# The retention gate as one ScalarE function, and the last three stages' row loops written out

### What does this kernel compute?

```python
ret = jnp.einsum('bhij,bhjd->bhid', scores, v)
mean = ret.mean(axis=(2, 3), keepdims=True)
var = ret.var(axis=(2, 3), keepdims=True)
ret = (ret - mean) / jnp.sqrt(var + EPS)
ret = ret * gn_weight[None, :, None, None] + gn_bias[None, :, None, None]
y = ret.transpose(0, 2, 1, 3).reshape(b, s, HIDDEN)
g = x @ wg.T
mish = g * jnp.tanh(jax.nn.softplus(g))
return mish * y @ wo.T
```

### What does the change do?

The gate was copied from PSUM, clipped at 30 by VectorE, put through exponential, logarithm of one plus it, and tanh on ScalarE, and multiplied by the copy on VectorE. It becomes one ScalarE activation with the function Mish from PSUM to the gate's tile. Five signals go. The waits on the gate product ahead of the head output's scaling go too, since the tile `retT` no longer holds the gate in between. The loops over rows in the last three stages and the store loop become Python loops, so that each row has its own instructions and constant semaphore values. Two small scratch tiles grow, since each written-out use takes its own column.

```diff
-            def exp_gate(p, i):
-
+            def gate(p, i):
                 act.wait_ge(g_psum.sem, g_psum.at(i, p + 1))
-                activation(mish[:, p, :], rb.bank(("g", p))[:], ACT.Copy, g_ready)
-                th = retT[:, p, :]
-                act.wait_ge(g_cut.sem, g_cut.at(i, p + 1))
-                activation(th, th, ACT.Exp, exp_ready)
-
-            def tanh_gate(p, i):
-
-                th = retT[:, p, :]
-                act.wait_ge(exp_ready.sem, exp_ready.at(i, p + 1))
-                activation(th, th, ACT.Ln, sp_ready, bias=one_t[:, 0:1])
-                act.wait_ge(sp_ready.sem, sp_ready.at(i, p + 1))
-                activation(th, th, ACT.Tanh, tanh_ready)
+                activation(mish[:, p, :], rb.bank(("g", p))[:], ACT.Mish, g_ready)
...
                     if p + 1 == PAIRS:
-                        exp_gate(p, i)
+                        gate(p, i)
                     copy_scores(p, i)
                     if p + 1 < PAIRS:
-                        exp_gate(p, i)
-                    tanh_gate(p, i)
+                        gate(p, i)
...
-            def cut_gate(p, i):
-
-                dve.wait_ge(g_ready.sem, g_ready.at(i, p + 1))
-                nc.vector.tensor_scalar(retT[:, p, :], mish[:, p, :], 30.0, None, ALU.min).then_inc(g_cut.sem, 1)
-
-            def gate(p, i):
-
-                dve.wait_ge(tanh_ready.sem, tanh_ready.at(i, p + 1))
-                tensor_tensor(mish[:, p, :], mish[:, p, :], retT[:, p, :], ALU.mult, gate_ready)
-
             def gated(p, i):
...
-                dve.wait_ge(gate_ready.sem, gate_ready.at(i, p + 1))
+                dve.wait_ge(g_ready.sem, g_ready.at(i, p + 1))
                 tensor_tensor(retT[:, p, :], retT[:, p, :], mish[:, p, :], ALU.mult, y_ready)
...
-                    if p + 1 == PAIRS:
-                        cut_gate(p, i)
                     if p:
                         head_sums(p - 1, i)
-                    if p + 1 < PAIRS:
-                        cut_gate(p, i)
                     if p:
                         gated(p - 1, i)
                     if p == 0:
                         layer_norm(norm, following, after=None if norm is NB else NB)
-                    gate(p, i)
                     dve.wait_ge(ret_psum.sem, ret_psum.at(i, p + 1))
-
-                    dve.wait_ge(gate_ready.sem, gate_ready.at(i, p + 1))
-
...
-                with pe.Fori(0, B - 1) as i:
+                for i in range(B - 1):
                     unit_transposes(norm, 1, i)
...
-            with pe.Fori(0, B - 1) as i:
+            for i in range(B - 1):
                 heads(i)
```

More of the change, by code:

```diff
@@ L138, in hybrid_block @@
         var_shift = sb("var_shift", [P, TT])
-        scratch = sb("scratch", [P, 96])
-        scratch_act = sb("scratch_act", [P, 9])
+        scratch = sb("scratch", [P, 256])
+        scratch_act = sb("scratch_act", [P, 17])
         wabs = sb("wabs", [P, 1])
@@ L302, in hybrid_block @@
         g_ready = signal("g_ready", CC)
[L303 to L307, removed]
         sc_psum = signal("sc_psum", NHB * TT)
@@ L387, in rows_of @@
         def rows_of(dram, i):
-            return dram[bass.ds(i, 1)].rearrange("b (t p) h -> p (b t) h", p=P)
+            return dram[i:i + 1].rearrange("b (t p) h -> p (b t) h", p=P)
         def raise_signals(engine, places):
@@ L437, in _ @@
                 sp.wait_ge(raw_loaded, 16 * (m + 1))
-            with sp.Fori(0, B) as i:
+            for i in range(B):
                 sp.wait_ge(NF2.x_added.sem, NF2.x_added.at(i, TT))
-                sp.dma_start(rows_of(out, i), x[:, bass.ds(i * TT, TT), :]).then_inc(x_stored, 16)
+                sp.dma_start(rows_of(out, i), x[:, i * TT:(i + 1) * TT, :]).then_inc(x_stored, 16)
             sp.wait_ge(x_stored, 16 * B)
@@ L819, in _ @@
             act.wait_ge(head_start, 3)
-            nc.scalar.activation(scratch_act[:, 8:9], eps_t[:], ACT.Copy)
+            nc.scalar.activation(scratch_act[:, 16:17], eps_t[:], ACT.Copy)
             act.wait_ge(x_half_loaded, 16)
             act.wait_ge(x_loaded, 16)
-            act_spots = iter(range(8))
+            act_spots = iter(range(16))
             def normalise(norm, i, after=None):
@@ L842, in normalise @@
                 for tt in range(TT):
-                    activation(xh[:, tt, :], x[:, bass.ds(i * TT + tt, 1), :].rearrange("p a h -> p (a h)"), ACT.Identity, norm.xh_ready,
+                    activation(xh[:, tt, :], x[:, i * TT + tt, :], ACT.Identity, norm.xh_ready,
                                scale=sc[:, 2, tt:tt + 1], bias=sc[:, 3, tt:tt + 1])
@@ L1010, in ffn @@
                 unit(norm, 0, 0)
-                with act.Fori(0, B - 1) as i:
+                for i in range(B - 1):
                     unit(norm, 1, i)
@@ L1077, in _ @@
         def _(dve):
-            spots = iter(range(96))
+            spots = iter(range(256))
             def wait_apart(sem, value):
@@ L1133, in layer_norm @@
                         dve.wait_ge(x_loaded, 16)
-                    nc.vector.bn_stats(stats[:, tt, :], x[:, bass.ds(i * TT + tt, 1), :].rearrange("p a h -> p (a h)")).then_inc(norm.stats_step.sem, 1)
+                    nc.vector.bn_stats(stats[:, tt, :], x[:, i * TT + tt, :]).then_inc(norm.stats_step.sem, 1)
                 wait_apart(norm.stats_step.sem, norm.stats_step.at(i, TT))
@@ L1141, in add_to_x @@
                     dve.wait_ge(norm.out_psum.sem, norm.out_psum.at(i, tt + 1))
-                    row = x[:, bass.ds(i * TT + tt, 1), :].rearrange("p a h -> p (a h)")
+                    row = x[:, i * TT + tt, :]
                     tensor_tensor(row, banks.bank(("out", tt))[:], row, ALU.add, norm.x_added)
@@ L1315, in normalise @@
                 for tt in range(TT):
-                    nc.vector.tensor_scalar(xh[:, tt, :], x[:, bass.ds(i * TT + tt, 1), :].rearrange("p a h -> p (a h)"),
+                    nc.vector.tensor_scalar(xh[:, tt, :], x[:, i * TT + tt, :],
                                             sc[:, 2, tt:tt + 1], sc[:, 3, tt:tt + 1], ALU.mult, ALU.add).then_inc(norm.xh_ready.sem, 1)
@@ L1324, in ffn @@
                 layer_norm(norm, 1)
-                with dve.Fori(0, B - 2) as i:
+                for i in range(B - 2):
                     normalise(norm, i + 1)
@@ L1450, in _ @@
             dve.wait_ge(b_loaded, 16 * (1 + len(CB)))
-            with dve.Fori(0, B - 1) as i:
+            for i in range(B - 1):
                 heads(i, NB, i + 1)
@@ L1583, in ffn @@
                 unit(norm, 0, 0)
-                with pool.Fori(0, B - 1) as i:
+                for i in range(B - 1):
                     ln_scales(norm, i + 1)
```

### What did one profiled run look like?

How to read it: one execution, slowest core, us unless ns; L and a number is a source line. 1 busy time by engine, 2 the same in 40 slices (tenths; PEclk the granted TensorE clock), 3 DMA queues, 4 the chain that set the end, 5 groups by cost and what they waited for, 6 DMA issues and landing times.

```text
span 906.7 us, 10054 instructions
## 1 busy us (share of the span) xinstructions
PE 795.2 (88%) x3026; PEld 432.6 (48%) x3026; DVE 640.8 (71%) x1023; ACT 371.8 (41%) x632; POOL 479.8 (53%) x609
## 2 busy tenths in 40 slices
PE   4989988898989997566897998999899989998997
PEld 2334333332433332122585755576557655765476
DVE  3567999999899999986578366436643564366574
ACT  3343234242515142123563157316731573167464
POOL 3556779677856784553364164317421742174363
PEclk9999999999999999578898999999999999999999
DMA  9102000000000000000341000000000000000013
GB/s 320 76 14 79 1 0 1 1 0 1 0 1 0 1 1 0 1 1 0 112 173 47 1 1 1 0 0 0 0 0 0 0 0 1 0 1 1 0 47 139
DMA packets 10263, 23.15 MB, mean 26 GB/s; under 512 B 2930, under 2 KB 3954, under 8 KB 9204
## 3 DMA queue, kind: packets, MB, share of 16 engines
q1 hardware_dynamic: 10228, 22.72, 7.0%
HBM read 18.53 MB, written 4.19 MB: 25 GB/s over the span
## 4 chain that ended last, share of the span: by engine, by line
PE 46%; DVE 27%; issue 13%; ACT 9%; POOL 4%; DVEq 0%; POOLq 0%; ACTq 0%
DVE St L1192 8%; PE bank L778 5%; DVE bank L1088 5%; PE bank L536 5%; PE bank L491 5%; PE bank L493 5%; PE bank L492 5%; DVE xm L1091 4%; PE bank L517 3%; PE bank L688 3%; PE bank L689 2%; PE bank L600 2%; ACT L805 2%; ACT retT L805 2%; PE bank L506 2%
## 5 line engine op out<-in xcount | busy, mean ns | idle before, releaser
L1470 POOL TENSOR_TENSOR St<-St,rT 128x512 f32<-128x512 f32 x128 | 157.7, 1234 | 99.9 <-DVE St L1192 99.9
L1192 DVE TENSOR_TENSOR_SCAN St<-dT,bank 128x512 f32<-128x512 f32 x128 | 155.3, 1213 | 1.9
L1470 POOL TENSOR_TENSOR AT<-AT,c_causal 128x128 f32<-128x128 f32 x128 | 64.8, 530 | 131.2 <-ACT AT L805 129.4
L1470 POOL TENSOR_TENSOR xm<-xm,xnT 128x512 f32<-128x512 f32 x80 | 96.7, 1222 | 24.5 <-DVE xm L1091 24.5
L1088 DVE TENSOR_TENSOR bank<-bank,kT 128x512 f32<-128x512 f32 x128 | 86.3, 674 | 0.0
L562 PE MATMUL bank<-loT,sel_row 128*128 128x512 f32 x96 | 53.7, 600 | 34.2 <-DVE St L1192 34.2
L805 ACT ACTIVATE AT<-bank,c_shrink 128x512 f32<-128x512 f32 (+3 forms) x128 | 55.7, 540 | 38.2 <-PE bank L755 38.2
L1088 DVE TENSOR_TENSOR x<-bank,x 128x512 f32<-128x512 f32 (+1 forms) x64 | 42.9, 683 | 36.1 <-PE bank L778 13.3
L1091 DVE SCALAR_TENSOR_TENSOR xm<-bank,vecs,delta 128x512 f32<-128x512 f32 x80 | 55.6, 742 | 9.5 <-PE bank L506 9.3
L805 ACT ACT_TABLE_LOAD x48 | 61.6, 1283 | 0.9
L1470 POOL TENSOR_TENSOR loT<-AT,hiT 128x512 fp32r<-128x512 f32 x32 | 44.4, 1393 | 29.1 <-ACT hiT L805 29.1
(11 more groups left out here) (167 smaller groups left out, 1739.6 us busy)
## 6 DMA issues: line engine op xcount, KB each, us to landing
out<-x SPq DMA_DIRECT2D x4, 1024.0 KB, 4.3
x<-x_in SPq DMA_DIRECT2D x1, 2048.0 KB, 9.2
w_wx<-w_in_wx SPq DMA_DIRECT2D x1, 1280.0 KB, 8.6
x<-x_in SPq DMA_DIRECT2D x2, 512.0 KB, 3.7
x<-x_in SPq DMA_DIRECT2D x1, 1024.0 KB, 7.1
x<-w_in_wq SPq DMA_DIRECT2D x1, 1024.0 KB, 9.0
mish<-w_in_q_b SPq DMA_DIRECT2D x1, 1024.0 KB, 4.8
retT<-w_in_k_b SPq DMA_DIRECT2D x1, 1024.0 KB, 4.9
```

Of the source, the lines that this page charges most:

```text
L1192: nc.vector.tensor_tensor_scan(St[:, m % RING, 1:T + 1], dT[:, turn_of(i, m // DV), :], vb.bank(("vb", m, i))[:], 0.0, ALU.mult, ALU.add)\
L1470: nc.gpsimd.tensor_tensor(dst, a, b, op).then_inc(sig.sem, 1)
```

### How long did it take before?

| what | before |
|---|---|
| time, median of 3 runs | 909.47 us (909.23 to 910.19) |
| the profiled execution's own time | 908.48 us |
| its span | 906.7 us |
| TensorE (PE) busy | 795.2 us, 88% |
| VectorE (DVE) busy | 640.8 us, 71% |
| ScalarE (ACT) busy | 371.8 us, 41% |
| GpSimd (POOL) busy | 479.8 us, 53% |
| ScalarE table loads, whole kernel | 48 of 1283 ns each, 61.6 us |
| retention rows | about 500 to 857 us of the span |

### What was predicted before the run?

TensorE was taken to bound the retention stage; nearly all of 10.3 + 9.1 = 19.4 us of its waits should go, about 1 us returning and perhaps 1 us more won, giving 890 us, range 884 to 899 us.

### What happened to the run time?

Run time went down by 3.1%.

The changed kernel took 881.79 us, median of 4 runs (878.67 to 882.41), against 909.71 us (909.23 to 910.19) for the kernel before: a ratio of 0.9685, 95% interval 0.9666 to 0.9704, or 27.9 us less. The profiled execution spans 879.7 us, 27.0 us less than before.

The account below looks back on a forecast made before the run.

Parts of the forecast that it names:

- TensorE bounds the retention stage, and only its idle gaps can be won: Retention stage: TensorE is busy 84.3 to 84.7 us in a row of about 90 us, leaving only idle gaps.
- Two waits of 10.3 us on the shuffle and 9.1 us on the score copies, 19.4 us in all, are nearly all of the gain: TensorE's waits over four retention rows, for VectorE's shuffle and ScalarE's score copies: nearly all of 19.4 us should go.
- About 1 us may come back as waits on the masks, and perhaps 1 us more is won where they start earlier: GpSimd's causal masks: about 1 us may return as waits; perhaps 1 us more is won where the last masks start earlier.
- The first pairs through VectorE's late rotation, the last pair through ScalarE's late copies: Gate hand-overs: TensorE idles up to 1.74 us at earlier pairs, 2.29 us at the last; both starts move some 3 us earlier.
- VectorE clips late at the last pair because it waits for an earlier tanh: Last pair: VectorE, held by an earlier tanh, clips the gate late, so ScalarE idles 2.61 us and starts score copies late.
- ScalarE's saved busy time is off the path: ScalarE: its saved busy time, apart from the hand-overs, was claimed not to shorten the kernel.
- Writing the loops out does nearly nothing, since the last row, outside the loop, takes 90.0 us against 89.4 us for the looped row before it: Retention rows: written-out loops should gain nearly nothing, judged by the unlooped last row's 90.0 us against 89.4 us looped.
- Rival: the new function shares its table with no copy, so two loads a pair stand before the copies, 915 us: Score copies: two table loads per pair and instruction stalls lose 1 to 2 us a row; about 915 us, slower 0.04.

### Why was the prediction right in its mechanism and short in its sum?

The main cause: the old gate crossed from ScalarE to VectorE and back within each pair, both engines work through fixed queues, and TensorE, the engine that bounds the stage, idled behind them and then ran for a while at a lower granted clock (0.64 to 0.70 on average). The new gate never leaves ScalarE. With ScalarE kept as busy as before by work that nobody reads (371.3 us busy against 371.8 us), but without those hand-overs, the kernel took 881.4 us against the changed kernel's 881.79 us; with the loops written out and the old gate kept it took 908.5 us against 910.04 us for the kernel before. That VectorE lost its own clip and product with the waits is the one part that no run separates at the first three pairs; the trace before speaks for the waits there, 1.87 and 1.42 us in the second row against gaps of 1.74 and 0.82 us on TensorE.

- **TensorE bounds the retention stage, and only its idle gaps can be won.** The first half held: a row takes 82.7 us now with TensorE busy for 82.3 us. The second half is the step that failed: the sum priced a gap at its recorded idle time and put the clock behind it at nothing. The granted clock fell behind gaps: before, it averaged 0.66 to 0.70 around the last pair's weighted values in every row, and 0.64 behind an earlier pair in one. After, it stands at 1.00 there. About 4.8 us of the gain go with this.
- **Two waits of 10.3 us on the shuffle and 9.1 us on the score copies, 19.4 us in all, are nearly all of the gain.** Both went, down to 0.7 us. But the sum was short by 7.6 us over four rows. At the earlier pairs the stretch from the first score to the head-mean matmul shrank by 3.03 us a row, 12.1 us in four, where the waits recorded 10.3 us; the rest is that a score batch cut in two by the wait took TensorE longer (2.70 us against 2.43 and 2.50 us). At the last pair the copies start 2.92 us earlier and the weighted values end 3.73 us earlier a row, 14.9 us in four, where the wait recorded 9.1 us. This is the second row; the others agree within 0.2 us, but for a second drop of the clock in the third, told below.
- **About 1 us may come back as waits on the masks, and perhaps 1 us more is won where they start earlier.** This was mis-sized as well: nothing is seen to come back, and the earlier copies and masks gave about 2.6 us over the recorded wait. The weighted values consume the masked blocks one by one, so they end behind the last mask, and the masks follow the copies: the copies' start moved by 2.92 us, not by the 2.29 us that TensorE was seen to idle. The remaining 0.8 us a row at the last pair goes with the clock. Two runs have the same work at both clocks in different rows: with ScalarE given four table loads a pair it took 4.24 us at 0.66 and 3.52 us at 1.00, with the new gate at the first three pairs alone 4.27 us at 0.65 and 3.51 us at 1.00. So 0.7 us of it is seen by itself. The second drop, in the third row, was worth 1.55 us more.
- **The first pairs through VectorE's late rotation, the last pair through ScalarE's late copies.** Both were right as paths. With the new gate at the first three pairs alone the kernel took 892.1 us. With the old gate, but the last pair's exponential moved behind its score copies, it took 897.48 us. Against 908.5 us for the loops alone these are 16.4 and 11.0 us, and the whole gate is worth 26.7 us; that they come to 27.4 us is in part chance, since the first of these runs gains at the last pair too and both give some time back at the row's end. That VectorE clips late at the last pair because it waits for an earlier tanh was only a small part: with no tanh to wait for at the earlier pairs, ScalarE still idled 2.15 us for the clip, against 2.61 us. The rest is VectorE's own work on the pair before, which stands ahead of the clip.
- **ScalarE's saved busy time is off the path.** Right at the load of before, to within some 2 us: put back, it made a row 0.5 us longer in the trace and the median no longer (881.4 us). It is not free at any load: with four table loads a pair instead of two the kernel took 891.33 us, because the last pair's copies then started 3.47 us behind its scores instead of 1.21 us.
- **Writing the loops out does nearly nothing, since the last row, outside the loop, takes 90.0 us against 89.4 us for the looped row before it.** Right in the outcome: 0.9986 (0.9971 to 1.0) for the loops written out with the old gate. The comparison of the rows behind it was misread: the window of the looped row was cut 1.7 us before that row ended. The rows took 91.1 us (looped) and 89.0 us (not), and 1.55 us of that difference is the clock's second drop.
- **Rival: the new function shares its table with no copy, so two loads a pair stand before the copies, 915 us.** It did not come about. The retention stage went from 32 table loads to 1, beside 16 gates and 128 score copies. The Trainium skill, "ScalarE: Activation LUTs", section "Table sets: the hidden batching unit", says that cheap functions such as copy and identity are in every set; the trace agrees for the set of the new function. Its price was not tested in full: with two loads a pair put back, but only one of them ahead of the last pair's copies, these started 0.53 us later and the kernel took 881.4 us.

The terms of the span, in the two profiled executions, then are 12.1 us at the earlier pairs, 4 x 2.92 = 11.7 us from the earlier copies, about 4 x 0.8 + 1.55 = 4.8 us that go with the clock, less 0.55 us ahead of the stage and 1.2 us in the last stage: 26.9 of 27.0 us. What makes the last stage longer by 1.2 us was not followed; the stage varies between 48.5 and 50.2 us over the traced kernels.

### What carries over to other kernels?

Follow a chain of small operations across engines by who waits at each hand-over, not by how busy the engines are: here 70 us of ScalarE work went away, and put back where hardly anyone waited for it, it left the time at 881.4 us. Size a gap on the bounding engine by the stretch from the last work that ran freely to the next, in the rows of before, and look at the granted clock behind it; the recorded waits alone gave 19.4 of 27 us. Where one wait stands before a batch that others consume piece by piece, what is won is the shift of the batch, not the idle time of the consumer.

### What did the hardware show that was not expected?

The granted clock fell behind gaps of TensorE of about 2 us in otherwise dense work: in the second row before, 2.60 us busy in 4.80 us, then 0.66. It did not do so every time. Behind nearly the same gap in the run with twice the table loads (3.09 us busy in 4.60 us and 3.07 us in 4.60 us) it averaged 0.66 in one row and 1.00 in the next. Behind the second pair's gap of 1.7 us it fell in 4 of the 12 rows of the three kernels that had this gap (0.64 to 0.66, and 4.63 to 4.77 us for work of 3.22 us): in the third row before, in the fourth with the loops written out, and in the second and fourth with the last pair's exponential moved. In the four kernels without this gap that work took 3.2 us in each of 16 rows.

ScalarE's Mish from PSUM took 598 ns on 128x512, as long as the copy it replaced (593 ns).
